# First feed-forward: sixteen weight buffers instead of four, GpSimd's splits behind the norms, and two steps of the gates one expert later

## The chip, the cores and the metric
The kernel runs on one core of a Trainium2 chip. Its five engines work side by side and are ordered by semaphores alone: TensorE (PE), VectorE (DVE), ScalarE (ACT), GpSimd (POOL) and SyncE (SP, which here only issues DMAs). The metric is the device time of one execution in microseconds, as the median of the runs.

## The reference
Two transformer layers over x (1024 x 128, one batch) with a context of 6404 rows: cross-attention, feed-forward, cross-attention, feed-forward. The change touches the first feed-forward, a mixture of 16 experts of which each row uses four:

```python
xn = xf * rsqrt(mean(xf * xf) + EPS) * norm_scale          # xf: layer-normed x
logits = xn @ wg + bg
vals, idx = top_k(logits, 4); gates = softmax(vals)        # gate_full: 0 for the other 12
h = einsum('th,ehd->etd', xn, w1) + b1                     # all 16 experts, 128 -> 2*128
a = minimum(h[..., ::2], 7.0);  b = clip(h[..., 1::2], -7.0, 7.0)
s = a * sigmoid(1.702 * a) * (b + 1.0)
y = einsum('eti,eih->eth', s, w2) + b2                     # 128 -> 128
x = xf + einsum('eth,te->th', y, gate_full)
```

## The kernel before
All 16 experts are computed for all 1024 rows, one expert after another, and each one's result is multiplied by its gate column and added to `xres`. Activations lie transposed (features on the 128 partitions, 1024 rows along the free axis).

An expert's weights are one block of 128 x 386 fp32 in `ewb` (193 KB): the a half and the b half of w1, w2, and two bias columns. For precision the first product is done in fp16 pieces: weights and activations are split in a high and a low half, and three products are summed. The stages for expert e, by engine:

- SP loads the block (L540 for the first four, L548 for the others). There are `EWBUF` = 4 buffers; the load of expert e waits for `y_ready` of expert e - 4. Between the two, SP loads the next attention's weights `w1f` (L542, L544; 1.5 MB) and `ln1s` (L545).
- GpSimd makes the bias columns (L582, `nb_ready`), scales the weights (L585), copies the high half (L586) and subtracts for the low half (L587, `ew_split`). It does so as soon as the load has landed.
- TensorE, `expert_h` (L1141 to L1151): twelve 512-column products in fp16 (helper lines L884 to L886), for a and for b into the two halves of PSUM `S`. It waits for `ew_split` and, for each half, for ScalarE to have read the previous expert's (`a_ready`, `h_read`).
- ScalarE, `expert_act` (L769 to L786): two Relu reads of PSUM (L776, L779), the Sigmoid (L784) and one more Relu (L786). From the third expert on L776 also waits for `s_ready` of e - 2. After expert 3 ScalarE also copies the next attention's weights to fp16 (L801, it waits for the loads of `w1f`).
- VectorE, `expert_s` (L1710): two instructions of 128 x 1024, all inputs in SBUF (L1714, L1720), `s_ready`.
- TensorE, `expert_y` (L1153): eight fp32 products (sixteen records, L1159), into one of two pairs of PSUM banks of `T4`; it waits for `s_ready` and for the addition of e - 2.
- VectorE, `expert_add` (L1723): eight instructions of 128 x 128, from PSUM (L1729).

The orders are written out by hand. TensorE: h(0), h(1), h(2), y(0), the gates' transposes (L1177), h(3), the bias products with b2 (L1166), y(1), and from there h(e+2), y(e). VectorE: s(0), then for each e: s(e+1), add(e); after add(0) it adds the bias products to `xres` (L1742), which is what y(1) waits for, as they lie in the banks that y(1) writes. ScalarE: expert after expert; in expert 1, between L779 and L784, it copies the transposed gates to SBUF (L790, `copy_gates`), for which it waits for L1177, and the bias products wait for the copy.

Ahead of this come, on VectorE, the residual additions (L1640, L1641; `attn0_done`, on which SP issues the loads), the layer norm (L1337 to L1353), the second norm with its eight L1657 (`hat_ready`, on which TensorE transposes `xn`), the split of the activations (L1693, `fT_split`, on which h(0) waits), and the logits, the ranks among 16 (`ranks`, L1669 to L1686) and the gates (L1702 to L1706, `gates_ready`). Behind the stage come the norm of the second attention (L1337 again, L1748, L1750) and its long loop over head pairs.

Of the kernel before, what the change touches and what calls it, by code (L numbers as in the profile page):

```python
# [17 lines left out]
F16 = mybir.dt.float16  # L18
# [6 lines left out]
P = 128  # L25
# [17 lines left out]
E0 = 16  # L43
# [50 lines left out]
C_VROW = C_LN + 4  # L94
C_N = C_VROW + 1
EW = 3 * P + 2
EWBUF = 4
COPIED = 3
ARENA = 39984
W1_AT = 18240  # L100
# [10 lines left out]
def build(nc, x, ctx, ctx_t, mask, consts, mask_sel, w0, b0, bv0, norm_scale, wg0, bg0, ew0, b2,  # L111
          ln1, w1, wo, bo, wg1, we1, out):
    with ExitStack() as stack:
# [32 lines left out]
        r = Region(arena)  # L146
# [21 lines left out]
        r = Region(arena, ks_at)  # L168
# [7 lines left out]
        r = Region(arena, qz_at)  # L176
# [6 lines left out]
        r = Region(arena)  # L183
# [23 lines left out]
        r = Region(arena)  # L207
# [4 lines left out]

        r = Region(arena)
        fT = r.take(SQ)
        ewb = r.take(EWBUF * EW).rearrange("p (b n) -> p b n", b=EWBUF)
        fab = r.take(8 * SQ)
        fa, fb, fsig = ([fab[:, (2 * i + j) * SQ:(2 * i + j + 1) * SQ] for j in range(2)] for i in range(3))
        fs = [fab[:, (6 + j) * SQ:(7 + j) * SQ] for j in range(2)]
# [8 lines left out]
        halves0 = r.take(QT * E0 * E0, BF16)  # L227
        fT_hi = r.take(SQ, F16)
        fT_lo = r.take(SQ, F16)
        ew_hi = r.take(EWBUF * 2 * P, F16).rearrange("p (b n) -> p b n", b=EWBUF)  # L230
        ew_lo = r.take(EWBUF * 2 * P, F16).rearrange("p (b n) -> p b n", b=EWBUF)
        assert r.at <= W1_AT

        r = Region(arena, W1_AT)
# [1 line left out]
        w1_lo = r.take(3 * H * D1, F16)  # L236
        w1f_at = r.at
        w1f = r.take(3 * H * D1)
        r = Region(arena, w1f_at)
        wos = r.take(8 * D)  # L240
        we1s = r.take(E1 * D)
# [284 lines left out]
        @block.sync  # L526
        def _(sp):
            sp.dma_start(xres[:, :, :], x.rearrange("(t p) d -> p t d", p=P)).then_inc(ld_x, 16)
            sp.dma_start(cst[:, :], consts).then_inc(ld_cst, 16)
            sp.dma_start(cT, ctx_t).then_inc(ld_ctx_t, 16)  # L530
            full = (KT - 1) * P
            sp.dma_start(c_raw[:, 0:KT - 1, :], ctx[0:full, :].rearrange("(t p) d -> p t d", p=P)).then_inc(ld_ctx, 16)
            sp.wait_ge(raw_zeroed, 1)
            sp.dma_start(c_raw[0:LAST, KT - 1, :], ctx[full:SK, :]).then_inc(ld_ctx, 16)

            sp.wait_ge(attn0_done, 1)
            for dst, src in ((b2s, b2), (nscale, norm_scale), (wg0s, wg0), (bg0s, bg0)):
                sp.dma_start(dst, src).then_inc(ld_ffn0, 16)
            for b in range(EWBUF):
                sp.dma_start(ewb[:, b, :], ew0[b, :, :]).then_inc(ld_ew[b], 16)  # L540
            kq = 2 * H * D1
            sp.dma_start(w1f[:, 0:kq].rearrange("p (h n) -> p h n", n=D1),  # L542
                         w1[:, 0:2 * kq].rearrange("p (h n) -> p h n", n=P)[:, :, 0:D1]).then_inc(ld_w1, 16)
            sp.dma_start(w1f[:, kq:], w1[:, 2 * kq:]).then_inc(ld_w1, 16)  # L544
            sp.dma_start(ln1s, ln1).then_inc(ld_w1, 16)  # L545
            for e in range(EWBUF, E0):
                sp.wait_ge(y_ready, e - EWBUF + 1)
                sp.dma_start(ewb[:, e % EWBUF, :], ew0[e, :, :]).then_inc(ld_ew[e % EWBUF], 16)  # L548
            sp.wait_ge(w1_split, 1)
            for dst, src in ((wos.rearrange("p (c n) -> p c n", c=8), wo), (we1s, we1), (bo1, bo), (wg1s, wg1)):  # L550
                sp.dma_start(dst, src).then_inc(ld_end, 16)
            tiles = out.rearrange("(t p) d -> p t d", p=P)
            for t in (0, QT // 2):
                sp.wait_ge(ex1_added, t + QT // 2)
                sp.dma_start(tiles[:, t:t + QT // 2, :], xres[:, t:t + QT // 2, :]).then_inc(stored, 16)
            sp.wait_ge(stored, 32)

        @block.gpsimd
        def _(pool):
            steps = [0]  # L560

            def step(ins):

                steps[0] += 1
                ins.then_inc(pool_step, 1)
                pool.wait_ge(pool_step, steps[0])

            nc.gpsimd.memset(c_raw[:, KT - 1:KT4, :], 0.0).then_inc(raw_zeroed, 1)
            nc.gpsimd.memset(wmask_rows, 0.0)
            nc.gpsimd.memset(wsel, 0.0).then_inc(pads_zeroed, 1)  # L570
            step(nc.gpsimd.memset(wv, 0.0))
            nc.gpsimd.memset(wv[:, :, :, W0:W0 + 1], 1.0).then_inc(wv_const, 1)
            for c in range(KC):
                n = slice(512 * c, 512 * (c + 1))
                pool.wait_ge(yf_ready, c + 1)
                nc.gpsimd.tensor_copy(cn_hi[:, n], yf[:, c % 2, :]).then_inc(cn_hi_ready, 1)
                pool.wait_ge(cn_hi_ready, c + 1)
                nc.gpsimd.tensor_tensor(cn_lo[:, n], yf[:, c % 2, :], cn_hi[:, n], ALU.subtract).then_inc(cn_done, 1)

            for e in range(E0):  # L580
                pool.wait_ge(ld_ew[e % EWBUF], 16 * (e // EWBUF + 1))
                nc.gpsimd.tensor_scalar(nbias[:, e % EWBUF, :], ewb[:, e % EWBUF, 3 * P:3 * P + 2], -1.0, LIMIT,  # L582
                                        ALU.mult, ALU.add).then_inc(nb_ready, 1)
                b = e % EWBUF
                step(nc.gpsimd.tensor_scalar(ewb[:, b, 0:2 * P], ewb[:, b, 0:2 * P], SW, None, ALU.mult))  # L585
                step(nc.gpsimd.tensor_copy(ew_hi[:, b, :], ewb[:, b, 0:2 * P]))  # L586
                nc.gpsimd.tensor_tensor(ew_lo[:, b, :], ewb[:, b, 0:2 * P], ew_hi[:, b, :], ALU.subtract)\  # L587
                    .then_inc(ew_split, 1)

            pool.wait_ge(ld_end, 64)  # L590
            step(nc.gpsimd.tensor_scalar(wos, wos, SW, None, ALU.mult))
            hi, lo = (w.rearrange("p c n -> p (c n)") for w in (wo_hi, wo_lo))
            step(nc.gpsimd.tensor_copy(hi, wos))
            nc.gpsimd.tensor_tensor(lo, wos, hi, ALU.subtract).then_inc(wo_split, 1)

            for t in range(QT):
                pool.wait_ge(part_ready, t + 1)
                z = ex_part[:, t % 2, :, :]
                step(nc.gpsimd.tensor_tensor(z[:, 0:2, :], z[:, 0:2, :], z[:, 2:4, :], ALU.add))
                nc.gpsimd.tensor_tensor(z[:, 0, :], z[:, 0, :], z[:, 1, :], ALU.add).then_inc(part_summed, 1)  # L600
# [6 lines left out]
        def _(act):  # L607
# [187 lines left out]
            nc.scalar.activation(gate[:, :, :], gate[:, :, :], ACT.Exp).then_inc(gexp_done, 1)  # L795
            nc.scalar.preload_act_table(ACT.Sigmoid)
            for e in range(E0):
                expert_act(e, copy_gates if e == 1 else None)
                if e == 3:
                    act.wait_ge(ld_w1, 48)  # L800
                    nc.scalar.activation(w1_hi, w1f, ACT.Copy, scale=SW).then_inc(w1_hi_ready, 1)  # L801
# [511 lines left out]
        def _(dve):  # L1313
# [421 lines left out]
            for e in range(E0):  # L1735
                if e + 1 < E0:
                    expert_s(e + 1)
                expert_add(e)
                if e == 0:
                    dve.wait_ge(b2_ready, 1)  # L1740
                    dve.wait_ge(y_added, 1)
                    nc.vector.tensor_tensor(xres[:, :, :], xres[:, :, :], y8, ALU.add).then_inc(y_added, 1)  # L1742
            dve.wait_ge(y_added, E0 + 1)

            row_stats(xres)
# [217 lines left out]
```

## Time and profile before
| | us |
|---|---|
| median of 3 runs (lowest, highest) | 2054.73 (2052.51, 2055.89) |
| the profiled execution | 2055.81 |
| its span, first to last instruction | 2053.7 |
| busy in the span: TensorE / VectorE / ScalarE / GpSimd | 1833.8 / 1799.1 / 1639.5 / 99.6 |
| the stage's experts | about 451 to 568 of the span |

The page of the profile also divides the span in 40 equal slices with the busy share of each engine in tenths:

```profile
PE   2678888857769999999999999999999999999986
...
DVE  7988888556789999989999999998999999899985
ACT  2846666746659998988989999898999989899973
POOL 1300000013410000000000000000000000000001
PEclk8989999978989999999999999999999999999998
```

A slice is 51 us; the feed-forward is in the ninth to eleventh. A digit of 9 means 90% or more. In the last line the digits are the TensorE clock that was granted, in tenths of full speed. In the rows further down all times are microseconds from the start of the span; "128x1024 f32" is partitions by elements; a bracket gives the idle time of the engine before the instruction and what ended it.

### The profile page before, as it was taken

Reading aid. Unit: us, or ns where it says so; the run is one execution under the profiler, and the core shown is the slowest. Engines: PE = TensorE matmul, PEld = TensorE weight load, DVE = VectorE, ACT = ScalarE, POOL = GpSimd, SP = SyncE. Lnnn points to the kernel's source line nnn. Section 1 sums busy time; section 2 is a strip of 40 time slices with the busy share of each in tenths; the row PEclk is TensorE's granted clock in tenths of the full one; section 3 lists DMA queues with packets and bytes.
Section 4 is the critical chain, followed back from the end, with each engine's and each line's share of the span. In section 5 each row is a group of like instructions: output and inputs, shape, how many; then the busy total and the mean of one; then the engine's idle time right before and its main releaser. Section 6 shows DMA issues by size and latency. Waiting matters only on the chain.

```text
span 2053.7 us, 63261 instructions
## 1 busy us (share of the span) xinstructions
PE 1833.8 (89%) x28895; PEld 1087.7 (53%) x28895; DVE 1799.1 (88%) x1799; ACT 1639.5 (80%) x1716; POOL 99.6 (5%) x118
## 2 busy tenths in 40 slices
PE   2678888857769999999999999999999999999986
PEld 1312222124546666666666666666666666666664
DVE  7988888556789999989999999998999999899985
ACT  2846666746659998988989999898999989899973
POOL 1300000013410000000000000000000000000001
PEclk8989999978989999999999999999999999999998
DMA  4000000020000000000000000000000000000000
GB/s 161 1 1 1 1 1 1 1 50 24 24 23 3 2 3 2 2 3 2 3 2 3 2 3 2 3 2 3 2 3 3 3 3 3 2 3 3 2 3 11
DMA packets 12571, 18.82 MB, mean 9 GB/s; under 512 B 5378, under 2 KB 10020, under 8 KB 12172
## 3 DMA queue, kind: packets, MB, share of 16 engines
q1 hardware_dynamic: 11752, 13.89, 2.3%
q8 instruction: 230, 3.77, 0.8%
q10 hardware_dynamic: 548, 0.83, 0.1%
q14 instruction: 41, 0.34, 0.1%
HBM read 14.19 MB, written 0.52 MB: 7 GB/s over the span
## 4 chain that ended last, share of the span: by engine, by line
PE 62%; DVE 23%; ACT 9%; issue 3%; DMA 1%; POOL 1%; ACTq 0%; POOLq 0%; DVEq 0%
PE S L1227 20%; PE A L1244 9%; PE A L1248 7%; PE A L1246 7%; PE A L963 4%; DVE probs L1462 4%; PE A L999 4%; DVE xhat L1800 4%; DVE arena L1797 4%; ACT arena L839 3%; ACT arena L844 3%; DVE arena L1780 2%; DVE arena L1792 2%; PE A L1201 1%; PE A L1159 1%
## 5 line engine op out<-in xcount | busy, mean ns | idle before, releaser
L1227 PE MATMUL S<-arena 64*128 64x512 f16 x4896 | 601.1, 378 | 2.4 <-DVE arena L1780 1.4
L1797 DVE SCALAR_TENSOR_TENSOR arena<-arena 128x2048 f16<-128x2048 f32 x204 | 467.6, 2292 | 78.8 <-ACT arena L844 78.6
L1244 PEld LDWEIGHTS A<-arena 128*128 128x128 bf16 x4896 | 443.0, 98 | 141.3 <-issue 89.2
L1244 PE MATMUL A<-arena 128*128 128x65 f16 x4896 | 479.5, 193 | 10.6 <-DVE xhat L1800 6.9
L1246 PE MATMUL A<-arena 128*128 128x64 f16 x4896 | 476.6, 192 | 0.0
L839 ACT ACTIVATE arena<-S 128x1024 f32<-128x1024 f32 x408 | 396.4, 1024 | 92.9 <-PE S L1227 92.6
L1246 PEld LDWEIGHTS A<-arena 128*128 128x128 bf16 x4896 | 447.7, 98 | 0.0
L844 ACT ACTIVATE arena<-arena 128x2048 f32<-128x2048 f32 x204 | 390.0, 1912 | 6.5
L1227 PEld LDWEIGHTS S<-arena 64*128 64x128 f16 x4896 | 200.1, 94 | 268.9 <-issue 44.5
L1248 PE MATMUL A<-arena 128*128 128x65 f16 x3264 | 317.1, 194 | 0.0
L1248 PE MATMUL A<-arena,xhat 128*128 128x65 f16 x3264 | 316.9, 194 | 0.0
L1248 PEld LDWEIGHTS A<-arena 128*128 128x128 f16 x3264 | 298.3, 97 | 0.0
L1248 PEld LDWEIGHTS A<-arena,xhat 128*128 128x128 f16 x3264 | 298.1, 97 | 0.0
L682 ACT ACTIVATE arena<-S 128x1024 f32<-128x1024 f32 x208 | 200.6, 1022 | 110.7 <-PE S L986 110.7
L1462 DVE TENSOR_REDUCE probs<-A 128x2 f32<-128x832 f32 (+1 forms) x312 | 246.6, 820 | 36.6 <-PE A L963 29.7
L1800 DVE TENSOR_TENSOR xhat<-arena 128x2048 f16<-128x2048 f32 x102 | 233.8, 2292 | 3.5
L1800 DVE TENSOR_TENSOR xhat<-probs 128x2048 f16<-128x2048 f32 x102 | 233.8, 2292 | 3.5
L841 ACT ACTIVATE probs<-S 128x1024 f32<-128x1024 f32 x204 | 196.8, 1021 | 1.7 <-PE S L1227 1.7
L841 ACT ACTIVATE arena<-S 128x1024 f32<-128x1024 f32 x204 | 196.8, 1020 | 0.0
L1244 PEld LDWEIGHTS A<-arena,probs 128*128 128x128 bf16 x1632 | 147.6, 98 | 48.3 <-DVE xhat L1800 30.1
L963 PE MATMUL A<-arena 128*128 128x416 f16 x480 | 136.7, 358 | 37.5 <-DVE probs L1462 32.1
L1244 PE MATMUL A<-arena,probs 128*128 128x65 f16 x1632 | 159.8, 193 | 4.5 <-DVE xhat L1800 3.8
(254 smaller groups left out, 2530.0 us busy)
## 6 DMA issues: line engine op xcount, KB each, us to landing
arena<-in_ctx_t SPq DMA_DIRECT2D x1, 3328.0 KB, 13.4
arena<-in_ew SPq DMA_DIRECT2D x16, 193.0 KB, 2.4
arena<-in_w SPq DMA_DIRECT2D x1, 1024.0 KB, 8.2
probs<-in_w ACTq DMA_DIRECT2D x1, 576.0 KB, 4.9
xres<-in_x SPq DMA_DIRECT2D x1, 512.0 KB, 5.8
arena<-in_w SPq DMA_DIRECT2D x1, 512.0 KB, 8.6
arena<-in_wo SPq DMA_DIRECT2D x1, 512.0 KB, 3.6
arena<-in_we SPq DMA_DIRECT2D x1, 512.0 KB, 4.3
```

What stands on the lines that cost most here:

```text
L682: nc.scalar.activation(wp[:, k % PBUF, :], S[:, half, :], ACT.Exp, scale=1.0 / SCORE)\
L839: nc.scalar.activation(dst, S[:, half, :], ACT.Relu, bias=CLIP, scale=-scale).then_inc(s_read, 1)
L841: nc.scalar.activation(dst, S[:, half, :], ACT.Exp, bias=SHIFT1, scale=scale).then_inc(s_read, 1)
L844: nc.scalar.activation(probs1[g % PROBS], probs1[g % PROBS], ACT.Exp, bias=CLIP + SHIFT1, scale=-1.0).then_inc(relu_exp, 1)
L963: last = nc.tensor.matmul(o[:, i - at, 0:WCK], wqz[:, n // 2 % QZ, j, P * q:P * (q + 1)], wks[:, n // 2, WCK * kc:WCK * (kc + 1)], start=T ...
L1227: last = nc.tensor.matmul(S4[:, 2 * half + a, :], k[rows, keys], q[rows, p % 2, n], start=(i == 0), stop=(i == 2))
L1244: nc.tensor.matmul(o, p_hi, v1[:, t, a, D1:VW], start=(t == 0 and q % 3 == 0 and a == 0), stop=False, skip_group_check=True)
L1246: nc.tensor.matmul(o[:, 0:D1], p_hi, v1[:, t, a, 0:D1], start=False, stop=False, skip_group_check=True)
L1248: last = nc.tensor.matmul(o, plow1[g % 2][:, at:at + P], v1[:, t, a, D1:VW], start=False, stop=(t == KT - 1), skip_group_check=True)
L1462: nc.vector.tensor_reduce(wmp[:, n % 2, at:at + banks], src, AX.X, ALU.max).then_inc(ring_free, 1)
L1797: nc.vector.scalar_tensor_tensor(out=plow1[g % 2], in0=w, scalar=EXP_LO, in1=hi, op0=ALU.max, op1=ALU.subtract).then_inc(low_done, 1)
L1800: nc.vector.tensor_tensor(plow1[g % 2], w, hi, ALU.subtract).then_inc(low_done, 1)
```

## The change
The weights get sixteen buffers, placed behind the next attention's weights in the arena instead of among the feed-forward's own tiles; L548 with its waits goes, and L540 loads all sixteen blocks ahead of `w1f`. GpSimd's scaling of the first block waits for `hat_ready` (the end of L1657) and that of the fourth for `gates_ready`; the bias columns are made before each wait. The copy of the gates is done in expert 2. VectorE adds the bias products before add(1), behind s(2), instead of behind add(0).

```diff
-EWBUF = 4
+EWBUF = 16
...
-        ewb = r.take(EWBUF * EW).rearrange("p (b n) -> p b n", b=EWBUF)
...
-        ew_hi = r.take(EWBUF * 2 * P, F16).rearrange("p (b n) -> p b n", b=EWBUF)
-        ew_lo = r.take(EWBUF * 2 * P, F16).rearrange("p (b n) -> p b n", b=EWBUF)
...
         w1f = r.take(3 * H * D1)
+        ewb = r.take(EWBUF * EW).rearrange("p (b n) -> p b n", b=EWBUF)
+        ew_hi = r.take(EWBUF * 2 * P, F16).rearrange("p (b n) -> p b n", b=EWBUF)
+        ew_lo = r.take(EWBUF * 2 * P, F16).rearrange("p (b n) -> p b n", b=EWBUF)
...
             sp.dma_start(ln1s, ln1).then_inc(ld_w1, 16)
-            for e in range(EWBUF, E0):
-                sp.wait_ge(y_ready, e - EWBUF + 1)
-                sp.dma_start(ewb[:, e % EWBUF, :], ew0[e, :, :]).then_inc(ld_ew[e % EWBUF], 16)
...
                 b = e % EWBUF
+                if e == 0:
+                    pool.wait_ge(hat_ready, 2)
+                if e == 3:
+                    pool.wait_ge(gates_ready, 1)
...
-                expert_act(e, copy_gates if e == 1 else None)
+                expert_act(e, copy_gates if e == 2 else None)
...
                     expert_s(e + 1)
-                expert_add(e)
-                if e == 0:
+                if e == 1:
                     dve.wait_ge(b2_ready, 1)
                     dve.wait_ge(y_added, 1)
                     nc.vector.tensor_tensor(xres[:, :, :], xres[:, :, :], y8, ALU.add).then_inc(y_added, 1)
+                expert_add(e)
```

## Rows read from the trace of the kernel before

**Rows 1.** Table of windows: us, busy time (instructions) of each engine, TensorE clock, DMA share, GB/s
```profile
432.00:445.00 13.00, 0.40 (x2) 0.40 (x3) 12.00 (x40) 0.42 (x2) 7.02 (x14) 0.50 0.79 189
...
480.00:558.00 78.00, 64.38 (x356) 42.26 (x357) 56.69 (x124) 51.20 (x49) 41.16 (x44) 0.89 0.11 29
```

**Rows 2.** Waits, 480 to 560 us: who for whom, us, times, longest
```profile
DVE xres L1729 <- PE A L1159: 20.9, 7, 4.0
...
PE S L884 <- POOL arena L587: 13.0, 6, 2.3
```

**Rows 3.** Chain of waits, from the end of y(1): start, us, what
```profile
484.27 2.45 DMA arena<-in_ew
...
486.80 0.82 POOL small L582
...
487.70 1.85 POOL arena L585
...
490.08 0.65 POOL arena L587
```

**Rows 4.** VectorE in order of time: start, us, instruction, idle before and releaser
```profile
479.22 1.22 DVE L1742 TENSOR_TENSOR xres<-xres,A 128x1024 f32<-128x1024 f32 x1 [4.74 <-PE A L1166]
...
480.36 1.22 DVE L1714 SCALAR_TENSOR_TENSOR arena<-arena 128x1024 f32<-128x1024 f32 x1
...
484.28 2.16 DVE L1729 SCALAR_TENSOR_TENSOR xres<-A,small,xres 128x128 f32<-128x128 f32 x8 [1.45 <-PE A L1159]
...
488.74 2.15 DVE L1729 SCALAR_TENSOR_TENSOR xres<-A,small,xres 128x128 f32<-128x128 f32 x8
...
557.83 2.16 DVE L1729 SCALAR_TENSOR_TENSOR xres<-A,small,xres 128x128 f32<-128x128 f32 x8 [3.73 <-PE A L1159]
```

**Rows 5.** ScalarE in order of time: the gates' copy and the next layer's weights
```profile
467.79 1.01 ACT L790 ACTIVATE arena<-A 16x1024 f32<-16x1024 f32 x1 [6.29 <-PE A L1177]
...
480.06 2.75 ACT L801 ACTIVATE arena<-arena 128x3072 f16<-128x3072 f32 x1
```

**Rows 6.** TensorE in order of time: y(0), h(3), y(1), y(3), h(5), y(4)
```profile
464.83 2.05 PE L1159 MATMUL A<-arena 128*128 128x128 f32 x16 [1.44 <-DVE arena L1720]
...
471.84 0.58 PE L884 MATMUL S<-arena 128*128 128x512 f16 x1 [4.08 <-ACT arena L776]
...
480.59 3.65 PE L1159 MATMUL A<-arena 128*128 128x128 f32 x16 [1.40 <-DVE xres L1742]
...
495.07 1.95 PE L1159 MATMUL A<-arena 128*128 128x128 f32 x16
...
496.85 0.38 PE L884 MATMUL S<-arena 128*128 128x512 f16 x1
...
499.44 1.95 PE L1159 MATMUL A<-arena 128*128 128x128 f32 x16
```

**Rows 7.** VectorE's norms: the first norm, the second, and L1353's min/median/max of 436 to 440 us
```profile
10.36 2.14 DVE L1353 TENSOR_SCALAR xhat<-xres,small 128x128 f32<-128x128 f32 x8
...
436.47 2.92 DVE L1353 TENSOR_SCALAR xhat<-xres,small 128x128 f32<-128x128 f32 x8
...
441.06 3.49 DVE L1657 SCALAR_TENSOR_TENSOR arena<-xhat,small,arena 128x128 f32<-128x128 f32 x8
...
L1353 DVE TENSOR_SCALAR xhat<-xres,small x8: 341/406/834, 436.5 to 438.5; 128x128 f32<-128x128 f32 x8
```

**Rows 8.** GpSimd's split 4 and VectorE beside it, in order of time
```profile
469.60 0.85 POOL L585 TENSOR_SCALAR arena<-arena 128x256 f32<-128x256 f32 x1
...
469.78 1.30 DVE L1714 SCALAR_TENSOR_TENSOR arena<-arena 128x1024 f32<-128x1024 f32 x1 [5.01 <-ACT arena L784]
...
470.52 0.81 POOL L586 CAST arena<-arena 128x256 f16<-128x256 f32 x1
...
471.42 1.52 POOL L587 TENSOR_TENSOR arena<-arena 128x256 f16<-128x256 f32 x1
```

**Rows 9.** SP's queue: the first four loads
```profile
434.43 1.86 SPq L540 DMA_DIRECT2D arena<-in_ew  x4
```

More of the change, by code:

```diff
@@ L238, in build @@
         w1f = r.take(3 * H * D1)
+        ewb = r.take(EWBUF * EW).rearrange("p (b n) -> p b n", b=EWBUF)
+        ew_hi = r.take(EWBUF * 2 * P, F16).rearrange("p (b n) -> p b n", b=EWBUF)
+        ew_lo = r.take(EWBUF * 2 * P, F16).rearrange("p (b n) -> p b n", b=EWBUF)
+        assert r.at <= ARENA
         r = Region(arena, w1f_at)
```

## The prediction, made before the changed kernel was run
> **What bounds the kernel now.** I read the page's forty slices first: TensorE and VectorE are 80 to 90% busy nearly everywhere, with a weaker stretch around 430 to 570 us. That is the first feed-forward, the only part that the diff touches. Then I went through that stretch by table of windows, by waits, by the chain, and last engine by engine in order of time. Throughout, e is the expert; h(e) are its twelve first products (L884 to L886), s(e) its two VectorE instructions (L1714, L1720), y(e) its sixteen second products (L1159), add(e) its eight accumulations (L1729), and a to b' its four ScalarE instructions (L776, L779, L784, L786).
>
> From 480 to 558 us no engine is the bound by itself: of 78 us TensorE works 64.4, VectorE 56.7, ScalarE 51.2 [rows 1]. The waits say why: TensorE stands 13.0 us, six times, for GpSimd's last split (L587), and VectorE 20.9 us, seven times, for TensorE's y [rows 2]. The chain shows one such stall: the load of a weight buffer takes 2.45 us from the end of the y that freed it, then GpSimd's four instructions, of which the last ends at 490.73, 6.5 us after 484.27, and only then the next h begins [rows 3]. With four buffers, load e+4 can be issued only after y(e), and h(e+4) is wanted two experts later. The stall comes every second expert: add(1) starts at 484.28, add(2) at 488.74 with nothing late between (4.46 us), but add(13) only at 557.83 [rows 4]. So eleven steps from add(2) take 69.1 us, 6.28 each.
>
> Earlier lies a second hole: ScalarE reaches the gates' copy (L790) in expert 1 and stands 6.29 us for a transpose behind y(0) [rows 5]; TensorE, which needs ScalarE's a(2) for h(3), then stands 4.08 us and comes back at the low clock: its first product takes 0.58 us, the like one at 496.85 0.38 [rows 6].
>
> **Part 1: sixteen buffers.** Twelve waits of SP and the 6.5 us from freeing to h go. What is late next? VectorE's own step is 4.46 us [rows 4]; TensorE's is 4.37 at the full clock (495.07 to 499.44, of it 1.78 for y and 2.59 for h) [rows 6]; ScalarE's four instructions at about 1.0 each take 4.0, from the 1.01 of its copy [rows 5]. The two longest overlap: y(e) needs s(e), which VectorE has done one add earlier, so I take VectorE's 4.47. Eleven steps: 69.1 - 11 x 4.47 = 19.9 us saved.
>
> GpSimd is not free: it now splits one expert after another beside a VectorE that hardly pauses. An instruction that comes while VectorE has two inputs in SBUF stretches: L585 took 1.85 us beside one, 0.85 without, L587 1.52 instead of 0.65, and L586 0.81, some 0.4 of it waiting [rows 3, 8]. L1714 and L1720 hold 2.45 us of a step, add leaves 2.0 us. Into these fit what is left of L585 once it is let through (487.70 + 1.85 less the end of L1720 at 488.83: 0.7 us), L586 0.4, L587 0.65 and gaps of 0.08: 1.9 us, and L582 goes through between L1714 and L1720. The L1720 of that place is the one ahead of add(2), which starts at 488.74 [rows 4]. So one split fits in one step and GpSimd keeps the lead it starts with. VectorE pays in turn: a L1714 beside GpSimd's L585 and L586 took 1.30 us [rows 8], against 1.22 for the one at 480.36 [rows 4]. Nothing shows thirteen steps of this, so: at least 0; at most 0.5 a step, what the longest norm instruction was held (0.83 against 0.34 us [rows 7]), 6.5 in all. I take 0.08 for each of thirteen steps, the nearer row: 1.0 us lost.
>
> The twelve more loads are issued by SP at 0.46 us each [rows 9], 5.6 us, ahead of the next layer's weights (L542, L544). 16 x 193 KB and 1.5 MB are 4.7 MB; at the 189 GB/s of 432 to 445 us, idle part included [rows 1], they land 25 us after 434.4, at 459. The reader of the last of them (L801) comes at 472 or later below. Cost nothing; were that cover gone, each us late would be a us of ScalarE.
>
> **Part 2: splits behind the norms.** GpSimd's first four splits ran beside the norms. The eight L1353 took 2.92 us there and 2.14 in the first norm with GpSimd idle [rows 7]: 0.78. The eight L1657 took 3.49; the like instruction in add takes 2.15 for eight [rows 4]: 1.34. With GpSimd waiting for hat_ready at L1657's end, 2.1 us go from the path to the gates. Given back: splits 0 to 2 now lie beside L1693 to L1698 and the first rank instructions. Bounds 0 and 2 us (four short instructions held 0.5 each); I take 0.4. h(0) can't start before the split, about 3.1 us after hat_ready (one blocked by L1660's 1.2, then 1.9); the experts' products start only at about 451, over 6 us after that event (441.06 + 3.49 [rows 7]), with transposes, copies and logits between, which hides it. Net 1.7 us.
>
> The shared port: the norms' rows show both engines held. The Trainium skill (SBUF - State Buffer, section "SBUF: two separate sides") says that the pair is an exclusive lock and that whichever starts first has it "for the whole instruction", a VectorE instruction with two SBUF inputs against a GpSimd read included. By that rule, a L1714 that meets a just started L585 would wait out its whole length, at every step. The 1.30 of rows 8, where L585 had started first, speaks against the whole of it, the norms for some of it; it is the first rival.
>
> **Part 3: the copy and the b2 addition one expert later.** I walk on from y(0), in times of before. y(0) 464.83 (s(0) just done) to 466.8, gates' transposes to 467.7, where the copy's wait ends [rows 5, 6], as before. ScalarE now goes on: a(2) and b(2) need only s(0): 464.8 to 466.9. So h(3) starts at 467.7 rather than 471.84 and at the full clock: to 470.3. GpSimd's split 3 begins with gates_ready (2.5 us ahead of y(0)) beside s(0), s(1); if it gets through between them it is done at 464.7, if not 1.6 us after h(3) wants it; I take the first, the second goes into the range. The copy waits till 467.8, then sig(2), b'(2) to 470.7. VectorE: s(1) 464.8 to 467.3, add(0) to 469.4, s(2) to 472.3. The bias products follow h(3) at 470.3, 1.9 us, so the b2 addition (1.22) [rows 4] ends at 473.5 (was 480.4), y(1) 473.6 to 475.5, add(1) 475.6 (was 484.28). h(4) to 478.1, y(2) to 480.0, and s(3) fits in before it: add(2) 480.1, was 488.74: 8.6 us. ScalarE's L801 (2.75) [rows 5] falls at 474.6 to 477.3 and a(4) is wanted at 476.7; h(5) is not before 480, so it hides.
>
> Against it: TensorE idles 1.4 us between bias products and y(1), as at 480.59, where y(1) ran at the low clock, 3.65 us rather than 1.9 [rows 6]. I take that again: 1.7 lost. The end of the stage, where y(15) waits alone for s(15), I leave as it is; between y's two durations lie 1.7 us either way.
>
> **Sum.** 19.9 - 1.0 + 1.7 + 8.6 - 1.7 = 27.5 us. The profiled execution took 2055.8 (span 2053.7 and 2.1 around): 2028.3. It lay 1.1 above the median of the runs, so the median comes to 2027.
>
> **Rivals.** *VectorE is held by GpSimd*, at worst for a whole free L585, 0.85 us a step [rows 8]: for it the norms; against it the 1.30 us. 13 x 0.85 = 11 in place of 1.0: 2037. *The clock falls within the steps*: one low stretch as at 480.59 costs 1.7 us; if one in four of 3.5 us over 58 us is low, 7 us: 2034. For it the clock of 0.89 over 480 to 558 [rows 1]; against it that its low stretches follow the stalls that go. *GpSimd becomes the bound*: each of its instructions blocked, L582 0.9, L585 1.85, L586 0.81, L587 1.52 and gaps [rows 3, 8], 5.3 us a split. From gates_ready at 460.6, thirteen splits end at 530, h(15) and y(13) 4.4 later: add(13) at 534.5 instead of about 530.3 by my sum: 2031. TensorE would then still wait for L587. *Slower than before*: the next layer's weights, now behind twelve loads, hold ScalarE at L801 and the experts with it. It decides where they land after about 500 us, 27.5 behind my 472; that is 4.7 MB in 66 us or 71 GB/s against 189 measured. At 60 GB/s, 78 us, the time is 2067. *It doesn't do what it says*: if the six stalls had another cause, only parts 2 and 3 remain, 2046; rows 2 and 3 name the cause with no gap, so I give it nearly nothing.
>
> **Chances and range.** Forecast 0.65 (its own range 2021 to 2031); held VectorE 0.12; clock 0.10; GpSimd 0.08; no stall removed, or an unseen loss of all, 0.02; slower 0.03. Lower end: no give-backs and a fast y(15): 32 us saved, 2022; I go one lower. Upper end: all of 6.5 held, split 3 late by 1.6, two slow stretches in all and 1.5 lost in part 2: 2037, with 1 for the sum. A change under 0.2% (4 us) can't be told from none here. Faster by more 0.95, within 0.02, slower 0.03.
>
> **What would show it.** Right: no wait of L884 for L587 after 480 us; adds 4.5 us apart from add(2) on; h(3) directly behind the transposes at the full clock; L1353 at 2.14 and L1657 near 2.2 for eight; GpSimd done by 520. Wrong: L1714 or L1720 over 1.4 us (held), products of 0.43 us apart in the steps (clock), L1729 still waiting for y by 2 us or more, or ScalarE idle before L801.

## The result and the profile after

The changed kernel takes 2028.65 us (median of 4 runs, 2025.51 to 2031.33) against 2054.22 (4 runs, 2052.51 to 2055.89): a ratio of 0.9875, 95% interval 0.9863 to 0.9886, 25.6 us less by the medians. The forecast was 2027 with a range of 2021 to 2038. The profiled execution took 2027.43 us with a span of 2025.3; by the prediction's sum it should have taken 2028.3.

The table of windows, with the columns of [rows 1] (us, busy time of TensorE's products and weight loads, VectorE, ScalarE, GpSimd, the clock, DMA share, GB/s). The second window is shorter than that of before, as the stage now ends earlier:

```profile
432.00:445.00 13.00, 1.97 (x8) 1.57 (x8) 10.65 (x40) 0.85 (x3) 2.49 (x4) 0.50 0.74 234
480.00:530.00 50.00, 49.64 (x322) 34.77 (x320) 49.59 (x112) 47.10 (x47) 28.58 (x29) 1.00 0.01 1
```

TensorE and VectorE are now both busy for over 49.5 of 50 us, at the full clock (0.89 before, over 480 to 558 us), and no load runs beside them. In the first window the loads move 234 GB/s instead of 189, and GpSimd works 2.49 us there instead of 7.02. The waits from 470 to 535 us, for [rows 2] (who for whom, us, times, longest):

```profile
DVE xres L1731 <- PE A L1161: 3.6, 1, 3.6
...
PE A L1161 <- DVE xres L1743: 1.4, 1, 1.4
...
ACT arena L778 <- POOL small L580: 1.2, 1, 1.2
```

The line numbers of after are 2 higher than those of before on VectorE, TensorE and ScalarE (L1731 is the add, L1161 the y, L886 to L888 the h, L1743 the b2 addition, L1716 and L1722 the s). On GpSimd L580 makes the bias columns, and L587, L588 and L589 scale the weights, copy the high half and subtract for the low half. The wait of h for GpSimd's last instruction of a split is gone from the list. Left ahead of the steps are one wait of 3.6 us of VectorE for y(1), TensorE's 1.4 us ahead of y(1), and ScalarE's 1.2 us for one bias column. VectorE in order of time, for [rows 4, 7, 8]:

```profile
436.58 2.14 DVE L1355 TENSOR_SCALAR xhat<-xres,small 128x128 f32<-128x128 f32 x8
...
440.33 2.18 DVE L1659 SCALAR_TENSOR_TENSOR arena<-xhat,small,arena 128x128 f32<-128x128 f32 x8
...
450.18 3.43 DVE L1671 TENSOR_TENSOR arena<-small 128x256 bf16<-128x256 f32 x8
...
460.94 1.22 DVE L1716 SCALAR_TENSOR_TENSOR arena<-arena 128x1024 f32<-128x1024 f32 x1
462.19 1.30 DVE L1722 SCALAR_TENSOR_TENSOR arena<-arena 128x1024 f32<-128x1024 f32 x1
463.41 1.41 DVE L1716 SCALAR_TENSOR_TENSOR arena<-arena 128x1024 f32<-128x1024 f32 x1
464.85 1.54 DVE L1722 SCALAR_TENSOR_TENSOR arena<-arena 128x1024 f32<-128x1024 f32 x1
...
477.19 2.16 DVE L1731 SCALAR_TENSOR_TENSOR xres<-A,small,xres 128x128 f32<-128x128 f32 x8 [3.56 <-PE A L1161]
...
482.01 2.15 DVE L1731 SCALAR_TENSOR_TENSOR xres<-A,small,xres 128x128 f32<-128x128 f32 x8
...
531.12 2.15 DVE L1731 SCALAR_TENSOR_TENSOR xres<-A,small,xres 128x128 f32<-128x128 f32 x8
...
535.58 4.41 DVE L1731 SCALAR_TENSOR_TENSOR xres<-A,small,xres 128x128 f32<-128x128 f32 x16
```

The norms' eights take 2.14 and 2.18 us (2.92 and 3.49). From add(2) at 482.01 to add(13) at 531.12 it is 49.11 us, 4.465 a step. The last row is add(14) and add(15) without a gap. TensorE where it came back from a wait before the steps, for [rows 6], and ScalarE's copy and weight copy, for [rows 5]:

```profile
463.54 3.39 PE L1161 MATMUL A<-arena 128*128 128x128 f32 x16 [2.96 <-DVE arena L1722]
...
467.84 1.01 ACT L792 ACTIVATE arena<-A 16x1024 f32<-16x1024 f32 x1 [2.12 <-PE A L1179]
...
473.77 3.38 PE L1161 MATMUL A<-arena 128*128 128x128 f32 x16 [1.41 <-DVE xres L1743]
...
474.54 2.75 ACT L803 ACTIVATE arena<-arena 128x3072 f16<-128x3072 f32 x1
```

TensorE's clock has two levels in these traces, 1.2 and 2.4 GHz. The sixteen records of a y take about 2.0 us at the upper level and up to 3.8 at the lower. y(1) ran at the low clock as forecast; y(0) did too, which was not forecast. ScalarE waits 2.12 us for the transposes instead of 6.29, and its weight copy comes at 474.5.

### The profile page after: what moved, and what is told of

The parts are those of the page before. It is cut to its first block, busy times and chain, and to the rows that moved or that the text cites. A ratio compares the mean times of both kernels' runs of the same rounds, so it can differ in the third digit from the quotient of the medians.

```text
span 2025.3 us, 63261 instructions
## 1 busy us (share of the span) xinstructions
PE 1824.4 (90%) x28895; PEld 1087.1 (54%) x28895; DVE 1797.9 (89%) x1799; ACT 1639.4 (81%) x1716; POOL 99.6 (5%) x118
## 4 chain that ended last, share of the span: by engine, by line
PE 63%; DVE 23%; ACT 10%; issue 3%; DMA 0%; POOL 0%; ACTq 0%; POOLq 0%; DVEq 0%
PE S L1229 21%; PE A L1246 9%; PE A L1250 7%; PE A L1248 7%; PE A L965 4%; DVE probs L1464 4%; PE A L1001 4%; DVE xhat L1802 4%; DVE arena L1799 4%; ACT arena L841 3%; ACT arena L846 3%; DVE arena L1782 2%; DVE arena L1794 2%; PE A L1161 1%; PE A L1203 1%
```

## The experiments

To compare the kernels I cut each profiled span at three instructions of VectorE: the first residual addition, the first s (the gates are ready), and the first instruction of the norm behind the stage. All are from one profiled execution each; the medians are of the runs.

| kernel | us to the stage | norms to gates | experts | rest | median us |
|---|---|---|---|---|---|
| before | 430.15 | 32.15 | 106.02 | 1485.38 | 2054.22 |
| changed | 430.26 | 30.68 | 79.09 | 1485.27 | 2028.65 |
| a1_buffers_only | 430.17 | 35.21 | 85.66 | 1483.26 | 2039.2 |
| a2_four_buffers | 429.06 | 30.70 | 92.67 | 1485.37 | 2043.13 |
| a3_old_copy | 430.62 | 30.70 | 85.97 | 1485.41 | 2036.53 |
| a4_no_guard | 431.74 | 35.26 | 81.67 | 1485.43 | 2033.44 |
| b1_five | 430.27 | 30.68 | 80.79 | 1485.36 | 2028.31 |
| b2_dense_pool | 430.24 | 30.68 | 79.94 | 1485.44 | 2028.43 (1 run) |
| b3_bias_late | 429.16 | 30.69 | 79.13 | 1484.42 | 2026.06 |
| b4_transpose_first | 430.05 | 30.70 | 75.71 | 1485.44 | 2023.27 |
| c1_b2_early | 429.95 | 30.69 | 82.65 | 1485.51 | 2028.95 |
| c2_transpose_first_only | 429.41 | 30.68 | 79.37 | 1484.24 | 2028.21 |
| c3_one_guard | 430.40 | 33.11 | 80.40 | 1485.49 | 2030.66 |
| d1_filled | 429.52 | 30.70 | 77.17 | 1483.91 | 2023.41 |

The first and last columns, which no edit touches, differ by up to 2.7 and 2.3 us between executions; "norms to gates" repeats within 0.05 us where the edits agree. The experts' column moves by up to 3.6 between kernels with equal medians (changed and c1_b2_early), so a profile tells where time went and the medians how much. The medians come from several comparisons, each with runs of the kernel before at its side: its median was 2054.22 in that of the changed kernel, 2054.5 in that of the a kernels, 2052.61 for the b, 2054.8 for the c and 2055.05 for d1_filled. A difference of 1 to 2 us between medians of different comparisons can therefore not be told from none.

In the diffs below, "(the b2 addition)" stands for its two waits and the `tensor_tensor` behind them, "(the gates' transposes)" for their wait, loop and signal, and "(bias_product)" names the function that the line lies in.

**Each part alone.** First the buffers alone:

```diff
-                if e == 0:
-                    pool.wait_ge(hat_ready, 2)
-                if e == 3:
-                    pool.wait_ge(gates_ready, 1)
...
-                expert_act(e, copy_gates if e == 2 else None)
+                expert_act(e, copy_gates if e == 1 else None)
...
-                if e == 1:
-                    (the b2 addition)
                 expert_add(e)
+                if e == 0:
+                    (the b2 addition)
```

> Part 1 alone: sixteen buffers, GpSimd's splits without the two added waits, the gates' copy and the b2 addition where they were. My theory (the three parts add up, each by its own term): the stalls of TensorE for L587 go, which is worth 19 us, but the sixteen splits now run on through the norms and the ranks, which costs 1 to 3 us more than before; 2036 to 2039, adds 4.46 us apart once the copy is past, and the 4 us hole of TensorE at h(3) still there. Rival (the parts need each other: with the old copy the hole at h(3) lets the low clock in and the steps never settle at 4.46): less than 12 us saved, 2043 or more.

Measured: 2039.2 us (4 runs, 2036.45 to 2039.55), ratio 0.9935 (0.9912 to 0.9958), by 0.2 us above what was expected. The steps settle at 4.46, as in these two of its adds, twelve steps apart (53.5 us, 4.46 each):

```profile
493.07 2.15 DVE L1727 SCALAR_TENSOR_TENSOR xres<-A,small,xres 128x128 f32<-128x128 f32 x8
...
546.59 4.41 DVE L1727 SCALAR_TENSOR_TENSOR xres<-A,small,xres 128x128 f32<-128x128 f32 x16
```

TensorE's hole before h(3) is there at the same 4.08 us. The rival falls. The norms and ranks take 3.1 us longer than before.

Then the other two parts without the buffers:

```diff
-EWBUF = 16
+EWBUF = 4
...
+            for e in range(EWBUF, E0):
+                sp.wait_ge(y_ready, e - EWBUF + 1)
+                sp.dma_start(ewb[:, e % EWBUF, :], ew0[e, :, :]).then_inc(ld_ew[e % EWBUF], 16)
```

> Parts 2 and 3 without part 1: four buffers and SP's waits as before. Theory: what the norms and the copy give (about 9 us by the time that add(1) starts) is carried through unchanged, because the stalls come at a fixed period of y and load: 2045 to 2047, stalls of TensorE for L587 again some 13 us, six of them. Rival (with the buffers' own chain the bound, an earlier start is eaten by the first wait for a load, so that parts 2 and 3 are worth nothing alone): 2052 or more.

Measured: 2043.13 us (10 runs, 2039.83 to 2049.03), ratio 0.9955 (0.994 to 0.997), so more was gained than I expected by the median, and the scatter is 9 us. Its waits from 480 to 545 us, and its window:

```profile
PE S L889 <- POOL arena L592: 11.2, 11, 1.3
```

```profile
480.00:530.00 50.00, 40.77 (x252) 27.23 (x251) 40.88 (x91) 36.90 (x37) 34.04 (x37) 1.00 0.14 36
```

The stalls are eleven of about 1 us, one in every step, not six of over 2; the step is 5.57 us (add(2) 482.25, add(13) 543.51). And the clock is 1.00 where the kernel before had 0.89 and a step of 6.28. So the same buffers' chain gives either figure, and the difference is 0.7 us a step, 7.8 in eleven steps. The trace of the kernel before shows by itself that most of this goes with the clock. Here it is cut from one late add to the next, two steps at a time (columns as in [rows 1]):

```profile
497.05:509.82 12.77, 10.61 (x57) 6.69 (x56) 8.94 (x20) 8.34 (x9) 7.58 (x8) 0.87 0.12 31
509.82:520.92 11.10, 8.93 (x57) 6.06 (x56) 8.94 (x21) 8.14 (x9) 7.62 (x8) 1.00 0.14 36
520.92:533.97 13.05, 10.73 (x57) 6.55 (x57) 8.99 (x21) 8.24 (x9) 6.79 (x8) 0.87 0.13 32
533.97:545.05 11.08, 8.91 (x57) 6.04 (x56) 8.93 (x20) 8.23 (x9) 7.70 (x8) 1.00 0.14 36
545.05:557.83 12.78, 10.74 (x58) 6.70 (x59) 8.98 (x21) 8.24 (x9) 3.77 (x4) 0.87 0.07 17
```

Two steps take 11.1 us where the clock stays at 1.00, 5.55 a step as in a2_four_buffers, and 12.8 to 13.05 where it falls behind the stall. Four of the six stalls between add(2) and add(13) were followed by the low level, at 1.65 to 1.95 us each, 6.9 us in all. That a2's slower runs are those in which its clock falls as in the kernel before was not profiled. The rival (worth nothing alone) falls. The gains alone, by the medians of that comparison 15.3 and 11.4 us, come to 26.7 against 25.6 for the whole: they add up within what the intervals allow (3 to 5 us to either side on each).

**Part 3 undone.**

```diff
-                expert_act(e, copy_gates if e == 2 else None)
+                expert_act(e, copy_gates if e == 1 else None)
...
-                if e == 1:
-                    (the b2 addition)
                 expert_add(e)
+                if e == 0:
+                    (the b2 addition)
```

> The changed kernel with part 3 undone: copy in expert 1, b2 addition behind add(0). Theory: TensorE's hole of 4 us before h(3) and the low clock after it come back, add(2) is 7 to 8.6 us later and nothing of that is made up, since VectorE has no slack in its steps: 2036 to 2037. Rival (with sixteen buffers and TensorE at 4.37 beside VectorE's 4.46 a part of it is caught up): 2032 or less.

Measured: 2036.53 (4 runs, 2034.22 to 2038.26), 7.9 us over the changed kernel; experts 85.97 against 79.09. The hole is back as of old, and nothing is caught up:

```profile
472.33 0.58 PE L886 MATMUL S<-arena 128*128 128x512 f16 x1 [4.08 <-ACT arena L778]
...
480.81 3.52 PE L1161 MATMUL A<-arena 128*128 128x128 f32 x16 [1.41 <-DVE xres L1744]
```

**Which half of part 3.** Only the b2 addition is put back behind add(0); the copy stays in expert 2.

```diff
-                if e == 1:
-                    (the b2 addition)
                 expert_add(e)
+                if e == 0:
+                    (the b2 addition)
```

> The changed kernel with one half of part 3 undone: the copy stays in expert 2, but VectorE's b2 addition goes back behind add(0), ahead of s(2). Theory (of part 3 the copy is what counts): VectorE then does s(2) in the 3.6 us in which it waits for y(1) anyway, add(1) at 477 as in the changed kernel: 2028 to 2029, no difference. Rival (the order of VectorE counts too): s(2) is 2.5 us later, y(2) and all adds with it: 2031.

Measured: 2028.95 (4 runs, 2028.57 to 2030.93), the changed kernel's time. s(2) then starts at 474.86 instead of 469.83 and ends at 477.65, just before y(1) does (477.82), so VectorE's own order is worth nothing that the runs can show. As far as they tell, the copy is the whole of part 3.

**GpSimd's waits.** Both away, and then the second alone:

```diff
-                if e == 0:
-                    pool.wait_ge(hat_ready, 2)
-                if e == 3:
-                    pool.wait_ge(gates_ready, 1)
```

> The changed kernel without GpSimd's two waits, so that its sixteen splits run on from 437 us through the norms, the ranks and the first experts. Theory: the norms take 2.1 us more again (2.92 and 3.49 us for the eights), and the ranks, whose instructions have two inputs in SBUF, are held by up to 0.5 us each time that a split's instruction is in flight, 1 to 4 us: 2032 to 2035. Rival (the ranks lose nothing, as GpSimd is the one that is blocked): 2031. If GpSimd's waits are worth nothing: 2029.

```diff
-                if e == 3:
-                    pool.wait_ge(gates_ready, 1)
```

> The changed kernel without GpSimd's wait for gates_ready; the one for hat_ready stays. So the splits run on through the ranks, but not beside the norms. With neither wait the time was 2033.4, with both 2028.65, 4.8 us apart, of which the norms are 2.1 by their own durations. Theory: the ranks make up the rest, 2.7 us: 2031 to 2032. Rival (they are hidden by h(2) and y(0) on TensorE, the norms being all that counts): 2029.

Measured: 2033.44 (4 runs, 2032.63 to 2036.24) without both, 2030.66 (4 runs, 2029.56 to 2032.24) without the second; 4.8 and 2.0 us over the changed kernel. The stretch from norms to gates says the same more sharply: 35.26, 33.11 and 30.68 us. Below are the ranks of c3_one_guard. Their first eight take 4.28 us, against 3.43 for the same eight in the changed kernel above and 2.76 in the kernel before, where GpSimd was idle by then:

```profile
450.34 4.28 DVE L1669 TENSOR_TENSOR arena<-small 128x256 bf16<-128x256 f32 x8
...
456.72 1.55 DVE L1677 TENSOR_TENSOR arena<-arena 128x512 bf16<-128x512 bf16 x3
458.31 2.26 DVE L1682 TENSOR_TENSOR arena<-arena 128x1024 bf16<-128x1024 bf16 x3
```

So the norms are worth 2.15 (35.26 less 33.11), as their own durations said, and the ranks 2.4. What was expected of a4_no_guard held; c3_one_guard came out 0.3 us under its range of 2031 to 2032, nearer to it than to the rival's 2029.

**How many buffers.**

```diff
-EWBUF = 16
+EWBUF = 5
...
+            for e in range(EWBUF, E0):
+                sp.wait_ge(y_ready, e - EWBUF + 1)
+                sp.dma_start(ewb[:, e % EWBUF, :], ew0[e, :, :]).then_inc(ld_ew[e % EWBUF], 16)
```

> The changed kernel with five buffers instead of sixteen, and SP's waits back (load e after y(e-5)). Theory (what counts is that load 2.4 us and split 2.4 to 4.2 us fit in the time from y(e-5) to h(e)): with five buffers that is two steps, 8.9 us, so no stall is left: adds 4.46 us apart, 2029 within 2. Rival (GpSimd must be far ahead, because VectorE's instructions block it): it falls back to a stall in every step or every second one, 2033 or more.

Measured: 2028.31 (4 runs, 2025.07 to 2029.26), ratio 0.9875, the changed kernel's. Adds are 4.46 apart and no h waits for a split. One more buffer than four is the whole of part 1; the other eleven are worth nothing that can be measured. The reason is in the prediction's chain: from the end of the y that frees a buffer to the end of the split it takes 6.5 us, and with four buffers the h that wants it is due one step of 4.4 us later (TensorE then stands 2.2 us); with five it is due two steps later.

**Whether GpSimd holds VectorE back.**

```diff
+            for _ in range(24):
+                step(nc.gpsimd.tensor_scalar(cst[:, C_TRI:C_TRI + 2 * P], cst[:, C_TRI:C_TRI + 2 * P], 1.0, None, ALU.mult))
+
             pool.wait_ge(ld_end, 64)
```

> The changed kernel with 24 more GpSimd instructions of L587's form (128x256, fp32, one input in SBUF, result unused) right behind the sixteenth split, so that GpSimd hardly pauses beside VectorE's last steps and the norm after them. If the two engines lock each other out for whole instructions, each of VectorE's two instructions with two SBUF inputs (1.22 us) waits out what GpSimd has in flight, up to 0.85 us, and a step is 5 us or more while they run. If only GpSimd pays, as in the steps of the changed kernel, they stay at 1.22 and the steps at 4.46. I expect between: 1.3 to 1.6 us for those that meet one, steps of 4.5 to 4.9. How it bears on the first rival of the prediction is read from these durations, not from the time.

Its GpSimd, and two of VectorE's steps beside it, in order of time:

```profile
511.00 27.13 POOL L593 TENSOR_SCALAR cst<-cst 128x256 f32<-128x256 f32 x24
...
520.34 1.21 DVE L1719 SCALAR_TENSOR_TENSOR arena<-arena 128x1024 f32<-128x1024 f32 x1
521.58 1.30 DVE L1725 SCALAR_TENSOR_TENSOR arena<-arena 128x1024 f32<-128x1024 f32 x1
522.81 2.15 DVE L1734 SCALAR_TENSOR_TENSOR xres<-A,small,xres 128x128 f32<-128x128 f32 x8
524.88 1.21 DVE L1719 SCALAR_TENSOR_TENSOR arena<-arena 128x1024 f32<-128x1024 f32 x1
526.12 1.30 DVE L1725 SCALAR_TENSOR_TENSOR arena<-arena 128x1024 f32<-128x1024 f32 x1
527.35 2.15 DVE L1734 SCALAR_TENSOR_TENSOR xres<-A,small,xres 128x128 f32<-128x128 f32 x8
```

With GpSimd hardly pausing, a step is 4.54 us: 0.08 more than 4.46, all of it in the second instruction of s. GpSimd's own instructions took 1.13 us each instead of 0.85. So in these steps VectorE loses 0.08, not 0.5 to 0.85, and my expectation of 1.3 to 1.6 us held only at its lower end, once a step.

This run has GpSimd instructions of one form only. What the other forms of a split cost VectorE can be read from the changed kernel itself, at s(0) and s(1). These two are in flight when the second instruction of each s starts (462.19 and 464.85, above):

```profile
461.10 1.76 POOL L587 TENSOR_SCALAR arena<-arena 128x256 f32<-128x256 f32 x1 [9.44 <-DVE small L1708]
...
463.83 1.49 POOL L589 TENSOR_TENSOR arena<-arena 128x256 f16<-128x256 f32 x1
```

L587 had 0.67 us to go, and L1722 took 1.30; L589 had 0.47 to go, and L1722 took 1.54. The same holds in all the traces but that of b2_dense_pool. Of the s instructions, the some 330 that start with no GpSimd instruction in flight take 1.21 to 1.23 us. One that starts while a copy (L588) or a subtraction (L589) has more than 0.15 us to go is longer by what that instruction has left, less 0.14 us, and 1.69 is the longest. Beside a scaling (L587) it is longer by what is left less 0.59, and by nothing when less is left. So VectorE does wait for GpSimd, until shortly before the recorded end. It loses nothing in the changed kernel's steps because there each scaling starts just behind the second s instruction, and GpSimd is the one that waits. The Trainium skill (SBUF - State Buffer, section "SBUF: two separate sides") has the loser block for the winner's whole instruction. On GpSimd's side these traces agree (an L587 of 1.84 us beside the s), and on VectorE's side they agree up to these 0.14 and 0.59 us, of which they don't show the cause.

**A better order of the bias products.** Two kernels in the same place: first the bias products move behind y(2), and the b2 addition behind add(2).

```diff
-                if e:
-                    pe.wait_ge(y_added, max(e, 2))
+                if e >= 2:
+                    pe.wait_ge(y_added, {2: 1, 3: 4}.get(e, e))
...
-                pe.wait_ge(gateT_copied, 1)          (bias_product)
+                pe.wait_ge(y_added, 2)
...
             expert_h(3)
-            bias_product()
+            pe.wait_ge(gateT_copied, 1)
             expert_y(1)
             for e in range(2, E0):
                 if e + 2 < E0:
                     expert_h(e + 2)
                 expert_y(e)
+                if e == 2:
+                    bias_product()
...
-                    dve.wait_ge(y_added, e + 1)
+                    dve.wait_ge(y_added, e + (e > 2))
...
-                if e == 1:
+                expert_add(e)
+                if e == 2:
                     dve.wait_ge(b2_ready, 1)
-                    dve.wait_ge(y_added, 1)
+                    dve.wait_ge(y_added, 3)
                     nc.vector.tensor_tensor(xres[:, :, :], xres[:, :, :], y8, ALU.add).then_inc(y_added, 1)
-                expert_add(e)
```

> The changed kernel with the bias products behind y(2) instead of ahead of y(1), and VectorE's b2 addition behind add(2). In the changed kernel TensorE stands 1.4 us between the bias products and y(1), y(1) then runs at the low clock, and VectorE stands 3.6 us. Theory: y(1) directly behind h(3) at the full clock, add(1) at about 472.5 instead of 477.2, and add(3) some 3.3 us earlier than now, as ScalarE's weight copy then is what is late: 2025 to 2026. Rival (the time goes to the next wait of the same size, ScalarE's a(4) behind its 2.75 us copy): 2028 or more.

Measured: 2026.06 (4 runs, 2025.55 to 2026.3), ratio 0.9869 (0.9853 to 0.9886): 2.6 us under the changed kernel by the median, but the two ratios' intervals overlap, and 1.6 of it lie between the medians of the kernel before in the two comparisons. So this gain isn't clear of noise. add(1) came at 472.54, as expected. Then also the gates' transposes ahead of y(0), and the copy behind expert 1:

```diff
             expert_h(2)
-            expert_y(0)
             (the gates' transposes)
+            expert_y(0)
...
-                expert_act(e, copy_gates if e == 2 else None)
+                expert_act(e)
+                if e == 1:
+                    copy_gates()
```

> As the one with the bias products late, and the gates' transposes ahead of y(0), with the copy behind expert 1 on ScalarE. The transposes fall in the 3 us in which TensorE waits for s(0), the copy in the 3 us in which ScalarE waits for the same. Theory: h(3) ends 2 us earlier, y(0) runs at the full clock since TensorE no longer stands idle 3 us before it, and from s(0) on VectorE is the bound without a gap: add(3) about 5 us earlier than in the changed kernel, 2023 to 2024. Rival (the clock falls anyway, or VectorE waits for ScalarE's s-inputs): 2025 to 2027.

Measured: 2023.27 (4 runs, 2022.88 to 2024.01), ratio 0.9855 (0.9838 to 0.9871), 5.4 us under the changed kernel by the medians and 4 by the ratios; it lies in the range that was expected. Its slowest run is 1.5 us faster than the changed kernel's fastest. Its TensorE before y(0), and VectorE around add(1) and add(2):

```profile
460.89 1.04 PE L1180 MATMUL A<-cst,small 128*16 128x128 f32 x8 [0.55 <-DVE small L1712]
...
463.36 2.05 PE L1163 MATMUL A<-arena 128*128 128x128 f32 x16 [1.43 <-DVE arena L1726]
```

```profile
466.14 2.15 DVE L1735 SCALAR_TENSOR_TENSOR xres<-A,small,xres 128x128 f32<-128x128 f32 x8
...
470.67 2.15 DVE L1735 SCALAR_TENSOR_TENSOR xres<-A,small,xres 128x128 f32<-128x128 f32 x8
...
475.13 2.15 DVE L1735 SCALAR_TENSOR_TENSOR xres<-A,small,xres 128x128 f32<-128x128 f32 x8
```

add(0) to add(2) are one step apart each: VectorE waits for nobody there. In the same comparison this kernel beats b3_bias_late by 2.8 us, with no overlap of their runs. The transposes alone, with the bias products still ahead of y(1):

> The changed kernel with the gates' transposes ahead of y(0) and the copy behind expert 1, the bias products still ahead of y(1). It tells the clock at y(0) apart from the wait at y(1). In the changed kernel TensorE stands 2.96 us before y(0), which then takes 3.39 us. Theory: with 1.0 us of transposes within that stretch the clock stays at its upper level, y(0) takes 2.0, and h(3) starts 2 us earlier, 1 of it the transposes and the rest the clock; the idle time before y(1) and its low clock remain: 2026 to 2027. Rival (the late bias products are what made the better kernel, the transposes nothing): 2028 to 2029.

Measured: 2028.21 (4 runs, 2025.88 to 2029.29), which is the changed kernel's time. In its profile y(0) took 2.05 us and h(3) came earlier, so the mechanism was there, and add(2) stood 1.7 us nearer to the gates (19.4 against 21.1 us). But the idle time before y(1) grew to 2.06, since the b2 addition stands behind s(2) on VectorE, and y(15) ran at the low clock. The expected 2026 to 2027 was missed.

**The clock by itself.**

```diff
             expert_h(2)
+            for _ in range(12):
+                nc.tensor.matmul(T4[:, 3, :], ew_hi[:, 2, 0:P], fT_hi[:, 0:512], start=True, stop=True)
             expert_y(0)
...
             bias_product()
+            pe.wait_ge(y_added, 1)
+            for _ in range(6):
+                nc.tensor.matmul(T4[:, 3, :], ew_hi[:, 2, 0:P], fT_hi[:, 0:512], start=True, stop=True)
             expert_y(1)
```

> The changed kernel with TensorE's idle time before y(0) and before y(1) filled with products of 128x512 whose results nobody reads (twelve, 2.6 us, and six, 1.3 us, into a bank that y(0) and y(2) write later); nothing else differs. Theory (the low clock of y(0) and y(1) comes from the idle time before them): y(0) takes 2.0 us rather than 3.39 and y(1) 1.95 rather than 3.38, the add behind each comes that much earlier, and the time is 1.5 to 2.8 us lower: 2026 to 2027, with a smaller scatter of the runs than the changed kernel's 6 us. Rival (what delays the two is their waits for VectorE, the clock is chance): 2028.5 and the same scatter.

```profile
459.57 2.75 PE L1177 MATMUL A<-arena 128*128 128x512 f16 x12
462.83 2.05 PE L1161 MATMUL A<-arena 128*128 128x128 f32 x16 [0.50 <-DVE arena L1727]
...
470.25 1.47 PE L1187 MATMUL A<-arena 128*128 128x512 f16 x6
471.72 2.02 PE L1161 MATMUL A<-arena 128*128 128x128 f32 x16
```

Measured: 2023.41 (5 runs, 2023.02 to 2024.83), ratio 0.985 (0.9836 to 0.9863). Eighteen products that nobody reads make the kernel 5.2 us faster by the medians. y(0) takes 2.05 and y(1) 2.02 instead of 3.39 and 3.38; the scatter is 1.8 us instead of 5.8. The profiles account for 1.9 us in the experts and 2.1 outside the stage, in columns that vary as much between any two executions; so the sign and the two y are shown, but 2.4 to 3.7 of the 5.2 us are beyond the 1.5 to 2.8 that I expected, and I can't place them. The unread products cost nothing here because TensorE was waiting.

## Why the prediction was right, point by point

- *What bounds.* Right: the wait of h for GpSimd's split is gone, and five buffers do as well as sixteen.
- *Part 1, 19.9 us.* Measured 69.09 less 49.11, 20.0 us. VectorE's own step was the next bound to the hundredth (4.465 against 4.47). Of the 20.0, about 7 are the clock that fell behind the stalls (four stretches, 6.9 us, in the trace of the kernel before; 7.8 by the 5.57 us step of a2_four_buffers). My sum held them without naming them, since it went from one measured step to the other.
- *GpSimd beside VectorE, 1.0 lost.* The term was too large for the steps: they lost nothing (4.465), as a split falls into the same places of each step. The 0.08 is what VectorE loses when GpSimd doesn't pause. Where it did cost is ahead of them. s(0) and s(1) took 1.22, 1.30, 1.41 and 1.54 us, 0.6 more than four free ones, and the second instruction of s(3), at 480.51, took 1.58, 0.35 more. So the sign that I had set for "held", over 1.4 us, came three times in this trace, though never in the steps behind add(2). Nor did the 1.30 us speak against the lock, as I had argued: it is what the 0.67 us that L585 had left leads to. Split 3 did get through beside s(0) and s(1), 4.4 us behind the gates rather than 2.4, and was ready in time for h(3), 6.7 behind them.
- *Part 2, 1.7 us.* Measured 1.47 (32.15 less 30.68). Of it 2.09 came off the norms and 0.67 were given back in the ranks' first eight (3.43 against 2.76), for which I took 0.4. What I left out: this part is worth 4.8 us, not 1.7, to a kernel with sixteen buffers, because without it the splits run on through the ranks. Against the kernel before, that is no error of the sum.
- *Part 3, 8.6 less 1.7.* add(2) stands 21.07 us behind the gates instead of 26.44: 5.4 us, not 6.9. The step that failed is "y(0) as before": it took 3.39 us, not 2.05. The clock rose within h(0) here, at 452.5, and only in h(1) in the kernel before, at 456.7. So h(2) ended earlier, TensorE stood 2.96 us ahead of y(0) rather than 1.44, and the clock fell there, not only at y(1). The like edit with TensorE kept busy (d1_filled) gives the 2.05 back.
- *The end, 0.* It gave 1.6: y(15) ran in about 2 us here rather than 3.66, so that add(14) and add(15) follow without a gap. I had named both durations and taken the old one. It falls either way: behind an idle time of 2.41 us (2.48 in b2_dense_pool) y(15) took 2.05 us in five of the profiles with five or sixteen buffers, 3.45 to 3.65 in six (3.56 in b4_transpose_first) and 2.69 in one. So these 1.6 us are luck, and the change doesn't give them each time.
- *Loads in front of the next weights.* No cost; ScalarE's L803 ran straight behind expert 3.
- The sum of the experts' column: forecast 25.8 less, measured 26.93. Two misses, 1.5 and 1.6 us, have opposite signs, and the 1.0 for GpSimd was not lost in the steps. That the total is so near is in part luck.
- *Rivals.* None came about at its price. The one of the clock had the right engine and the wrong place: not in the steps but at both y before them. That of GpSimd holding VectorE by 0.85 us a step is refuted by the steps themselves (4.465) and by b2_dense_pool. Its mechanism is there all the same, in the norms, the ranks and the first s.

## What to carry to other kernels

Count the depth of a ring of buffers in steps: the load, the preparation and the product must fit between freeing and use, and here one buffer more was all of it (6.5 us to fit in one step of 4.4, or in two). The price of a short stall on TensorE is what it waits plus what its clock loses behind it; reorder small products into such gaps before making anything faster. Preparation on GpSimd should wait while VectorE has short, serial instructions that read SBUF, and may run beside a steady loop of long ones.

## What the runs showed of the hardware

- An idle time of 1.4 us on TensorE was followed by the low level (1.2 GHz) in one place and by the upper one (2.4 GHz) in another. In nine profiles y(1) stood 1.40 or 1.41 us behind the bias products, which have 16 rows, and took 2.74 to 3.65 us. y(0) behind 1.43 or 1.44 us took 2.05 in the kernel before (512-column products ahead), in b4_transpose_first and in c2_transpose_first_only (transposes ahead). What ran ahead is what differs in every case; that it is the cause is not shown by itself.
- With four buffers, idle times of 0.8 to 1.3 us in every step left the clock at 1.00 over 50 us (a2_four_buffers). Idle times of 2.0 to 2.3 us in every second step were followed by the low level in four cases of six (the kernel before), and one of 2.4 to 2.5 us at the stage's end by it in six of twelve, and in part in a seventh.
- An instruction of VectorE with two SBUF inputs that starts while GpSimd's copy or subtraction is in flight is longer by the rest of that instruction less 0.14 us: 1.54 us instead of 1.22 with 0.46 to 0.47 us left, 1.69 with 0.60 left (a4_no_guard). Short instructions in a row pay often: eight of the ranks went from 2.76 to 4.28 us under continuous splits, 0.19 each.
- The scatter of the runs goes with the clock at y(1). In b3_bias_late, b4_transpose_first and d1_filled y(1) is profiled at the upper level, and their runs scatter by 0.8, 1.1 and 1.8 us. The other changed kernels with more than one run scatter by 2.4 to 5.8, and by 9.2 with four buffers. These are four or five runs each (ten with four buffers), one profile each, and the link is not tested further.
